# Attention's last foreign tile: GpSimd adds two outer products, the tile's closing work moves inside its sums, and the magnitudes' sums go to units 28 and 29

### Which function is being tuned?

```python
def _L0_attn_ref(x, W_qkv, W_out):
    ...                                    # q, k, v: 16 heads of 8
    q = softmax(q, axis=-1) * Hs ** -0.5
    k_exp = jnp.exp(k - jnp.max(k, axis=2, keepdims=True))
    k_exp_cumsum = jnp.cumsum(k_exp, axis=2)
    kv_cumsum = jnp.cumsum(jnp.einsum('bhtc,bhtd->bhtcd', k_exp, v), axis=2)
    kv = kv_cumsum / (k_exp_cumsum[..., None] + 1e-09)
    xo = jnp.einsum('bhtc,bhtcd->bhtd', q, kv)
    ...
    return xo @ W_out.T

def _L0_ffn_ref(x, ...):                   # top 2 of 16 experts, and a shared one
    logits = xf @ gate_w.T
    ...
    for e in range(E):
        h = silu(xf @ w1[e].T + b1[e]) * (xf @ w3[e].T + b3[e])
        y = y + gatew[:, e:e + 1] * (h @ w2[e].T + b2[e])
    ...

def _L1_ffn_ref(x, W1, b1, W2, b2):
    def _quantize(W):
        gamma = jnp.mean(jnp.abs(W))
        return jnp.clip(jnp.round(W / (gamma + EPS)), -1.0, 1.0)
    ...

x = _layernorm(x + attention(x));  x = _layernorm(x + experts(x))          # layer 0
x = _layernorm(x + state_space_layer(x));  x = _layernorm(x + ternary_ffn(x))   # layer 1
```

### Which lines change?

For the last tile GpSimd forms the third product first, adds the first and the second to it in place, and TensorE takes this one sum where it took three products; the first two are still used singly by groups 1 and 2. The router of tile 6, the output of the group before and the projection of tile 7 are issued between the products of the first group's sum, the variance of tile 7 and the first gates' turn right behind it, and the normalisation and the router of tile 7 ahead of the third group. VectorE multiplies the third and the fourth group by the queries one behind the other, and only then sums over their keys. Up products 0 and 1 are issued ahead of the last read of banks 0 and 1, and the bias products behind the first gate product. The low parts of the down weights, the load of the ternary weights and ScalarE's copies of the turned gates are issued later than before. The sums of the ternary weights' magnitudes move from units 44 and 45 to units 28 and 29.

```diff
@@ -511,9 +511,10 @@
                     sp.dma_start(b2_raw[0:E, :], io["b2"]).then_inc(s("b2_in"), 16)
                     sp.dma_start(w_l1[:], io["w_l1"]).then_inc(s("l1_w_in"), 16)
 
-            sp.wait_ge(s("window_ps"), summed_to(CH * (NF - 1) + 1))
-            sp.dma_start(tern_w[:], io["tern_w"].rearrange("p (b n) -> p b n", n=P)).then_inc(s("tern_in"), 16)
-
+            def ternary_weights():
+
+                sp.wait_ge(s("window_ps"), summed_to(CH * (NF - 1) + 1))
+                sp.dma_start(tern_w[:], io["tern_w"].rearrange("p (b n) -> p b n", n=P)).then_inc(s("tern_in"), 16)
 
             def store(k):
 
@@ -556,6 +557,8 @@
                 if u == 0:
                     rows_of(t)
                 spread_gates(n)
+                if n == 1:
+                    ternary_weights()
 
             for i in range(NW):
                 sp.wait_ge(s("y_out"), i + 1)
@@ -632,6 +635,15 @@
                 for c in range(1, WANT):
 
                     ge(pool, s("window_ps"), summed_to(CH * (t - 2) + c) if n >= 2 else summed_to(CH * NO - 1) if n == 1 else 0)
+                    if t == NF - 1 and c == WANT - 1:
+                        acc = product_at(t, c)
+                        link(outer(t, BLOCK - WANT + c, acc))
+                        for j in range(1, c):
+                            done = pl.tensor_tensor(acc, acc, product_at(t, j), ALU.add)
+                            if j < c - 1:
+                                link(done)
+                        done.then_inc(s("place_done"), 1)
+                        continue
                     outer(t, BLOCK - WANT + c, product_at(t, c)).then_inc(s("place_done"), 1)
 
             for t in range(NO):
@@ -650,7 +662,6 @@
             for t in range(NO + 1, NF):
                 first_outer(t)
                 turned_outers(t)
-            weights_low(2)
 
             def split_tokens(t):
                 pool.wait_ge(s("t_hi_done"), t + 1)
@@ -697,6 +708,7 @@
                 pl.tensor_tensor(x0[:, part_at(i)], x0[:, part_at(i)], res[:, part_at(i)], ALU.add).then_inc(s("sum_done"), 1)
 
             split_tokens(0)
+            weights_low(2)
             for v in range(END):
                 t, u = divmod(v, UNITS)
                 if u == UNITS - AHEAD and t + 1 < NF:
@@ -886,11 +898,6 @@
                     query_exp(1)
                 if t:
                     evac_xo(t - 1)
-                if t == NF - 1:
-                    for k in range(FIRST_TURNS):
-                        n = CH * E * len(TURNS[k])
-                        act.wait_ge(s("first_turn_ps"), k + 1)
-                        a.activation(turned_gates[k][0:n, :], bank[0:n, 2 + k, 0:P], ACT.Copy).then_inc(s("first_turned"), 1)
                 if ahead and t >= NO:
                     evac_values(t + 2)
                 if t >= 2:
@@ -909,6 +916,11 @@
                     evac_yc(t - 1)
                 if ahead:
                     evac_kexp(t + 2, (1,))
+                if t == NF - 1:
+                    for k in range(FIRST_TURNS):
+                        n = CH * E * len(TURNS[k])
+                        act.wait_ge(s("first_turn_ps"), k + 1)
+                        a.activation(turned_gates[k][0:n, :], bank[0:n, 2 + k, 0:P], ACT.Copy).then_inc(s("first_turned"), 1)
                 if t:
                     scale_of(t - 1)
                 if more:
@@ -1273,6 +1285,13 @@
                         for r in range(EARLY, BLOCK - WANT + 1):
                             pe.wait_ge(s("place_done"), LATE * (t - NO) + r - EARLY + 1)
                             summed(tri, single_at(r), False, False)
+                            if r == EARLY:
+                                group_out(g - 1)
+                                router(t - 2)
+                        project(t - 1)
+                        pe.wait_ge(s("place_done"), LATE * (NF - NO))
+                        summed(before, product_at(t, WANT - 1), False, True)
+                        return
                     else:
                         pe.wait_ge(s("place_done"), LATE * (t - NO) + 1)
                         summed(tri, single_at(EARLY), True, False)
@@ -1409,23 +1428,59 @@
                 if t + 2 < NF:
                     queries(t + 2)
 
+            def three(to, blk, hi, lo, start, stop):
+                mm(to, w_lo[:, blk, :], hi, start=start, stop=False)
+                mm(to, w_hi[:, blk, :], lo, start=False, stop=False)
+                return mm(to, w_hi[:, blk, :], hi, start=False, stop=stop)
+
+            def tokens_split(v):
+
+                if v % UNITS == 0:
+                    pe.wait_ge(s("t_hi_done"), v // UNITS + 1)
+                    pe.wait_ge(s("t_lo_done"), v // UNITS + 1)
+
+            def up_product(v):
+                t, u = divmod(v, UNITS)
+                if v == 0:
+                    tokens_split(v)
+                    pe.wait_ge(s("first_turned"), FIRST_TURNS)
+                ge(pe, s("up_done"), v - 1)
+                three(up_bank(v), UP_B + u, t_hi[t % 2][:], t_lo[t % 2][:], True, True).then_inc(s("updone_ps"), 1)
+
+            def gate_product(v):
+                t, u = divmod(v, UNITS)
+                if v:
+                    tokens_split(v)
+                if v == 2:
+                    pe.wait_ge(s("logit_done"), NF - 1)
+                ge(pe, s("hid_done"), v - 2)
+                three(gate_bank(v), GATE_B + u, t_hi[t % 2][:], t_lo[t % 2][:], True, True).then_inc(s("gate_ps"), 1)
+
             for t in range(NF):
                 more, ahead = t + 1 < NF, t + 2 < NF
                 for c in range(CH):
                     g = CH * t + c
-                    if g == CH * (NF - 1) + 1:
+                    if not more and c == 2:
+                        router(t - 1)
+                    window_sums(g)
+                    if not more and c == 2:
+                        up_product(0)
+                        up_product(1)
+                    if not more and c == CH - 1:
+                        pe.wait_ge(s("prod_done"), 2 * CH * NF)
+                        gate_product(0)
                         bias_sums()
-                    window_sums(g)
                     if c == 0 and t < NO:
                         turn_queries(t)
                     if alone(g):
                         keys_and_queries(t)
-                    if g:
+                    if g and g != CH * (NF - 1):
                         group_out(g - 1)
                     state(g)
                     if g == CH * (NF - 1):
+                        variance(t - 1)
                         turn_first_gates()
-                    if c == 0 and t >= 2:
+                    if c == 0 and t >= 2 and more:
                         router(t - 2)
                     if g == 0:
                         queries(1)
@@ -1440,7 +1495,7 @@
                         values(t + 2)
                     if c == 1 and t >= NO and ahead:
                         turn_kexp(t + 2, (0,))
-                    if c == (2 if t < NO else 1) and t:
+                    if c == (2 if t < NO else 1) and t and more:
                         project(t - 1)
                     if c == 1 and t >= NO and ahead:
                         turn_kexp(t + 2, (1,))
@@ -1449,38 +1504,10 @@
                         turn_kexp(t + 2)
                     if t + 1 == NO and c >= 2:
                         turn_kexp(t + 2, (c - 2,))
-                    if c == (CH - 1 if t < NO else 2) and t:
+                    if c == (CH - 1 if t < NO else 2) and t and more:
                         variance(t - 1)
                     if c == CH - 1 and not alone(g):
                         keys_and_queries(t)
-            def three(to, blk, hi, lo, start, stop):
-                mm(to, w_lo[:, blk, :], hi, start=start, stop=False)
-                mm(to, w_hi[:, blk, :], lo, start=False, stop=False)
-                return mm(to, w_hi[:, blk, :], hi, start=False, stop=stop)
-
-            def experts_up(v):
-                t, u = divmod(v, UNITS)
-                k = t % 2
-                if u == 0:
-                    pe.wait_ge(s("t_hi_done"), t + 1)
-                    pe.wait_ge(s("t_lo_done"), t + 1)
-                def up_product():
-                    ge(pe, s("up_done"), v - 1)
-                    three(up_bank(v), UP_B + u, t_hi[k][:], t_lo[k][:], True, True).then_inc(s("updone_ps"), 1)
-
-                if v == 0:
-
-                    pe.wait_ge(s("first_turned"), FIRST_TURNS)
-                    up_product()
-                    router(NF - 2)
-                    pe.wait_ge(s("prod_done"), 2 * CH * NF)
-                if v == 2:
-                    pe.wait_ge(s("logit_done"), NF - 1)
-                ge(pe, s("hid_done"), v - 2)
-                three(gate_bank(v), GATE_B + u, t_hi[k][:], t_lo[k][:], True, True).then_inc(s("gate_ps"), 1)
-                if v:
-                    up_product()
-
             def experts_down(v):
                 t, u = divmod(v, UNITS)
                 k = t % 2
```

(19 more changed lines are left out.)

### What does the profiler show before the change?

One profiled execution on the slowest core, in us unless ns is written; L12 is line 12 of the kernel. 1 busy time (PEld: TensorE's weight loads), 2 busy tenths in 40 slices (PEclk: granted clock), 3 DMA queues, 4 the chain that ended last, 5 costly groups with the idle time before them and its releaser, 6 DMA issues.

```text
span 488.7 us, 6646 instructions; the slowest of 8 cores (485.4 to 488.7 us)
## 1 busy us (share of the span) xinstructions
PE 458.6 (94%) x1952; PEld 311.8 (64%) x1952; DVE 392.4 (80%) x625; ACT 251.6 (51%) x440; POOL 324.7 (66%) x317
## 2 busy tenths in 40 slices
PE   8898999999999998989999979979899999998896
PEld 5565555656565553557777857757576677775685
DVE  2789878889989899879989899887678876876343
ACT  1544444635444453165545645444355645467895
POOL 2899998989798979116766757487584946684000
PEclk9999999999999999999999998999899999999899
DMA  7720101101010000043222323122221322120001
GB/s 212 251 102 3 42 3 43 42 3 43 1 43 0 1 1 0 7 148 119 87 89 90 92 75 103 58 88 80 67 88 66 104 72 95 48 83 0 1 1 44
DMA packets 15639, 30.46 MB, mean 62 GB/s; under 512 B 3028, under 2 KB 4452, under 8 KB 15348
## 3 DMA queue, kind: packets, MB, share of 16 engines
q1 hardware_dynamic: 15044, 29.72, 19.6%
q10 hardware_dynamic: 432, 0.28, 0.3%
q0 software_dynamic: 128, 0.04, 0.1%
HBM read 29.21 MB, written 0.82 MB: 61 GB/s over the span
## 4 chain that ended last, share of the span: by engine, by line
PE 62%; DVE 21%; issue 6%; ACT 5%; POOL 3%; DMA 1%; DVEq 0%; POOLq 0%; ACTq 0%
PE bank L1265 9%; PE bank L1457 8%; PE bank L1459 7%; PE bank L1458 7%; PE bank L1294 4%; PE bank L1187 3%; DVE work L2034 3%; DVE work L2041 2%; PE bank L1170 2%; PE bank L1501 2%; POOL h_lo L691 2%; DVE prod_b L1779 2%; PE bank L1330 1%; PE bank L1291 1%; PE bank L1650 1%
## 5 line engine op out<-in xcount | busy, mean ns | idle before, releaser
L691 POOL TENSOR_TENSOR h_lo<-work,h_hi 128x512 fp32r<-128x512 f32 x81 | 104.9, 1298 | 88.5 <-ACT h_hi L943 80.9
L1030 ACT ACTIVATE bank<-bank,vec 128x512 f32<-128x512 f32 x72 | 47.2, 656 | 59.7 <-PE bank L1459 59.6
L1457 PE MATMUL bank<-t_hi,w_lo 128*128 128x512 f32 x162 | 70.5, 435 | 3.6 <-DVE work L2034 2.7
L943 ACT ACTIVATE h_hi<-work 128x512 fp32r<-128x512 f32 x81 | 50.7, 626 | 31.1 <-DVE work L2041 27.2
L1459 PE MATMUL bank<-t_hi,w_hi 128*128 128x512 f32 x162 | 64.7, 399 | 0.0
L1458 PE MATMUL bank<-t_lo,w_hi 128*128 128x512 f32 x162 | 64.6, 399 | 0.0
L593 POOL TENSOR_TENSOR x<-work 128x1024 f32<-128x1024 f32 x28 | 55.6, 1985 | 11.8 <-issue 10.8
L2041 DVE TENSOR_TENSOR work<-work,bank 128x512 f32<-128x512 f32 x72 | 49.5, 687 | 3.3 <-ACT bank L1030 0.9
L593 POOL TENSOR_TENSOR work<-work 128x1024 f32<-128x1024 f32 x21 | 40.6, 1951 | 6.1 <-ACT work L761 5.4
L1457 PEld LDWEIGHTS bank<-t_hi,w_lo 128*128 128x128 f32 x162 | 31.1, 192 | 16.1 <-DVE work L2034 4.9
L2034 DVE SCALAR_TENSOR_TENSOR work<-bank,vec,single_b 128x512 f32<-128x512 f32 x36 | 27.0, 749 | 11.9 <-PE bank L1459 9.7
(11 more groups left out here) (340 smaller groups left out, 1051.4 us busy)
## 6 DMA issues: line engine op xcount, KB each, us to landing
single_b<-gate_rows SPq DMA_DIRECT2D x72, 128.0 KB, 2.9
prod_b<-gate_rows SPq DMA_DIRECT2D x72, 128.0 KB, 2.8
xT<-in_keys_x SPq DMA_DIRECT2D x8, 512.0 KB, 3.6
x<-in_token_x SPq DMA_DIRECT2D x1, 1792.0 KB, 11.0
x<-in_w_moe SPq DMA_DIRECT2D x1, 1728.0 KB, 14.8
x<-in_token_x SPq DMA_DIRECT2D x1, 512.0 KB, 10.3
tern_w<-in_tern_w SPq DMA_DIRECT2D x1, 512.0 KB, 3.7
out<-work SPq DMA_DIRECT2D x4, 128.0 KB, 1.8
```

Of the source, the lines that this page charges most:

```text
L691: pl.tensor_tensor(h_lo[v % DEEP][:], hid[v % DEEP], h_hi[v % DEEP][:].bitcast(F32), ALU.subtract).then_inc(s("h_lo_done"), 1)
L943: a.activation(h_hi[v % DEEP][:], hid[v % DEEP], ACT.Copy).then_inc(s("h_hi_done"), 1)
L1030: a.activation(gate_bank(v), gate_bank(v), ACT.Silu, bias=vcol("b1", u)).then_inc(s("silu_done"), 1)
L1457: mm(to, w_lo[:, blk, :], hi, start=start, stop=False)
```

### How long did it take before?

| | before |
|---|---|
| median of 3 runs, us | 492.91 (491.74 to 493.49) |
| profiled execution's own time, us | 490.48 |
| its span on the slowest core (core 6), us | 488.7 |
| granted TensorE clock of the eight cores | 0.985 to 0.996 |
| PE busy, us (share) | 458.6 (94%) |
| DVE busy | 392.4 (80%) |
| POOL busy | 324.7 (66%) |
| ACT busy | 251.6 (51%) |
| PE's share of the chain that ended last | 62% |

### What happened to the run time?

New time over old: 0.9858, so faster.

The kernel takes 485.09 us after the change (median of 4 runs, 484.31 to 485.56) where it took 492.91 us before. The ratio is 0.9858, with a 95% interval of 0.9830 to 0.9886, so about 7.0 us less. The prediction was 489.8 us, with 488.0 to 491.8 us as its range: the side is right, the size is not.

What follows compares the result with a forecast made beforehand. TensorE was taken to bound the seam before the change and the units after it, VectorE the seam after the change. The seam's 3.0 us kept, with the magnitudes' move at nothing, gave 489.8 us, range 488.0 to 491.8.

Steps and rivals of the forecast that it cites:

- The seam: Between attention and the experts: the gate product starts 3.3 us earlier, of which 3.0 us was kept.
- GpSimd's two additions: Last tile: 2.36 us each, sum ready at about 197.7 us, before TensorE needs it at about 199, so costing nothing.
- The last read of banks 0 and 1: End of the seam, ahead of unit 0's gate product: at about 210.4 us in place of 213.7.
- VectorE's chain to it: Last tile, from 200.78 us: three multiplications of 1.45 us, one of 1.29, two sums of 1.22, a normalisation of 0.7.
- VectorE as the only limit of the seam: At the seam: the gates' small operations hold VectorE until 200.78 us, and from there it bounds the seam.
- The magnitudes' sums: Units 44 and 45 to 28 and 29: removed 2.2 us wait equals about 2.5 us of new work, within 1 us.
- the clock as a danger at units 28 and 29 only: Other side: VectorE's work there stalls TensorE, clock falls, seam gives only 1 us: 494.5 us; chance of slower 0.06.

### Why the prediction had the side right and the size wrong

The prediction was 3.1 us less, and 7.0 us less was measured. The main cause of the 7.0 us is two gains, of which the prediction took one as nothing: about 3 us at the seam between attention and the experts, and 3 to 4 us from moving the sums of the ternary weights' magnitudes away from units 44 and 45. With the sums put back there the kernel took 488.1 us: by its ratio of 0.9942 that is 2.9 us less than before, and 3.0 us more than the whole change's 485.1. The two were timed apart; by the two ratios, 0.9942 and 0.9858, the move's part is 4.1 us.

**The seam: right, 3.0 us predicted, 2.9 measured.** GpSimd's two additions took 2.35 us each and were done at 197.8 us, ahead of the 199.4 us at which TensorE takes their sum. The last read of banks 0 and 1 ended at 210.2 us where 210.4 was predicted and 213.7 was before, and the units ran 3.1 us ahead. With TensorE taking all three products again the time was 488.2 us, 3.1 us more: the four matmuls cut from the sum are nearly all of the gain, the reordering around them gives about 0.6 us. That the last read came out to 0.2 us is partly luck, as two misses cancelled: VectorE's chain to it started at 202.2 us and not at 200.8, and took 8.0 us and not 9.6, with multiplications of 1.28 us in place of 1.45 and hardly a wait between them.

**VectorE as the only limit of the seam: partly right.** Its small gate operations did hold the first multiplication, but one of them was held up in turn, to 201.6 us, by GpSimd's work on the low parts of the weights. When that work was taken out of their way the multiplication started 1.5 us earlier and the units only 0.5 us earlier, since tile 7's variance and ScalarE's two roots then held VectorE.

**The magnitudes' sums: the step that failed.** The prediction set the removed wait of 2.2 us at unit 46 against 2.5 us of new work at units 28 and 29 and took them as equal, within 1 us. At full clock this came true. The step failed because it put the clock behind the old wait at nothing.
- The new place cost 2.0 us against cores at full clock and 1.75 us against those whose clock had fallen there: units 28 to 32 went from 10.8 and from 11.0 to 12.8 us. VectorE's new work was 3.6 us and not 2.5, as its first operation took 2.20 us beside GpSimd, but two small operations that GpSimd had held up before took 1.8 us less.
- The old place gave 2.4 us on a core that kept its clock: units 44 to 48 went from 14.5 to 12.1 us. So the move nets 0.4 to 0.7 us there, inside the 1 us.
- On three of eight cores before, and on five of eight with the sums put back, the gap in TensorE's work was followed by a fall of the granted clock (0.72 in the window behind it on one core, matmuls of 0.63 us in place of 0.40), which cost 1.55 us more, in one case 3.1. The time of the kernel is that of its slowest core, and in both traces that is a core that fell. Covering the gap with five matmuls of zeros, with the wait unchanged, took the kernel with the sums put back from 488.1 to 486.1 us (the middle of 485.9 and 486.4, on another chip) and kept all eight cores at full clock behind the gap. The Trainium skill says in "TensorE: Matmul & The Clock Gate", section "What's actually happening", that the clock follows how busy the array has been of late; the trace agrees on the cores that fell, with 0.56 behind the bare gap on one core and 1.00 behind the filled one, while three cores of eight kept 1.00 behind the bare gap.
- The prediction thought of the clock as a danger at units 28 and 29 only. There it did fall, before the change on seven cores and after it on four, but after it the fall cost nothing: units 28 to 32 took 12.8 us with it and without it, as VectorE bounds them.

**A clock gain at the seam, seen but not priced alone.** The kernel before, and two kernels with its seam, fell there too on 9 of 24 cores (granted clock 0.72 from 212 to 218 us, and 4.5 to 4.8 us in place of 3.25 for units 2 to 3); the five kernels with the new seam did so on 0 of 40. TensorE's busy time from 206 to 214 us rose from 6.7 to 7.5 us. In the profiled execution before no core fell both here and at unit 46. One that did would be behind by 3.1 us of the seam, 0.7 us of the wait, 1.55 us at unit 46 and up to 1.5 us here, an estimate of 6.9 us by these stretches, near the 7.0 measured; whether the slowest cores of the timed runs did so is not shown, only that their mean clock was lower (0.982 to 0.985, for 0.989 in the profiled execution).

### What carries over to other kernels?

A wait of the engine that bounds a stage is worth more than its length when the granted clock falls behind it, and among many cores it is a fallen one that sets the time: compare the cores, and the matmuls' durations behind each gap, before pricing a wait. A fall costs only where TensorE bounds the stage; at units 28 to 32, where VectorE bounded it after the change, a fall cost nothing. Side work goes where the bounding engine already waits or has slack, and its cost and its gain are each measured over several units, since neighbouring operations change with it: here two of VectorE's became 1.8 us shorter beside 3.6 us of new work. When a wait can't be removed, cheap matmuls in it can keep the clock, here worth some 1.9 us by two pairs of medians.

### What did the runs show of the hardware that was not expected?

Behind the gap of 2.2 us at unit 46 the clock fell on 8 of 16 cores in the two kernels with the bare gap, and on none of 48 in the six kernels where it was covered or gone. The same instruction stream on another core kept its clock; why is not shown. A shorter gap was followed by a fall too: at unit 28 before, TensorE waited 1.44 us, and behind it matmuls went from 0.40 to 0.63 us (core 2), with a lower clock in this stretch on seven of eight cores.

Some instructions of VectorE and GpSimd hold each other up for their whole length. After the change, at the magnitudes' sum (unit 28, core 7), VectorE:

```profile
289.95 2.20 DVE L1865 SCALAR_TENSOR_TENSOR work<-tern_w 128x1024 f32<-128x1024 f32 x1
```

and GpSimd:

```profile
289.81 1.26 POOL L702 TENSOR_TENSOR h_lo<-work,h_hi 128x512 fp32r<-128x512 f32 x1
291.03 1.18 POOL L680 TENSOR_TENSOR nw_a<-nw_y 128x8 f32<-128x8 f32 x1
292.29 0.20 POOL L681 TENSOR_TENSOR nw_a<-nw_a,nw_v 128x8 f32<-128x8 f32 x1
```

The VectorE operation took 1.23 us at unit 44 before; here it is 0.97 us longer, and GpSimd's operation ends 1.12 us behind its start. GpSimd's next one, on 8 columns, lasts until 292.21 us, just behind VectorE's end at 292.15. In the same way the 12-column operation of 0.17 us took 1.50 us, to 201.63 us, beside GpSimd's low parts, which ended at 201.60. The Trainium skill states the rule in "SBUF — State Buffer", section "SBUF: two separate sides": the two engines share a pair of ports as an exclusive lock, held for the whole instruction, and the loser waits. These rows agree, and with GpSimd's operation moved away the small one took 0.17 us again. The work that the move brought also shifted VectorE's later small operations off GpSimd's: 1.04 and 1.17 us before, 0.17 and 0.22 us after.

A load of ScalarE's function tables, 1.28 us, had stood between unit 0's gate product and its first use; with tile 7's router earlier it ran at 207.75 us, while ScalarE had nothing else to do, and the first silu started 5.0 us earlier (211.24 for 216.23). Only part of this counted, since VectorE's up operation of unit 0 then came last.
